# A mixture-of-experts layer: the front up to the expert tiles rebuilt, and the second layer's fold weights queued behind the second tile gather

## The chip, the cores and the metric

The kernel runs on one core of one Trainium2 chip. The metric is the device time of one execution in microseconds; the profile counts from the start of the core's span. TensorE is written PE, VectorE DVE, ScalarE ACT, GpSimd POOL, and SyncE, which issues most DMAs, SP.

## What is computed

The input x is 8 batches of 256 rows of 128 values; two layers are added to it one after the other. Cut to what matters here, the first one is

```python
# condition: one 128x128 matrix per batch, mixed from 8
w_bot = einsum('bg,got->bot', y, weight * mask)
h = einsum('bnt,bot->bno', x, w_bot) + bias
# mixture of experts over the 2048 rows, best 2 of 8
logits = h @ gate_w
top_v, top_i = top_k(logits, 2);  top_p = softmax(top_v)
expert_out = sum over the two experts of top_p * ((silu(h@Wg[e]) * (h@Wu[e])) @ Wd[e])   # 352 wide
shared = (silu(h @ Sg) * (h @ Su)) @ Sd                                                  # 176 wide
x = x + expert_out + shared
```

The second layer (a two-expert MLP by batch, attention, layer norms, a one-expert mixture whose two weight matrices w1 and w2 are multiplied together beforehand, "folded") follows and is not touched, except for when its weights are loaded.

## The kernel before, in words

Everything lies in one program per engine, each with its order written out by hand; semaphores join them. An engine works its own list strictly in order, so one late wait holds all that stands behind it.

The front, up to the first expert tile:

- `cond_weights` (line 895): four matmuls of 128x512 make the 8 mixed matrices in two PSUM banks, 32 rows of them at a time in the wrong place; 16 small copies of 32x128 on DVE (L1378) and 16 on ACT (L601) move them into `wbt`. `keep_warm` (L888) are matmuls on zeros whose result nobody reads.
- `h0_columns` (L911) makes h transposed, ACT adds the bias (L606) into `h0T`, `logits` (L882) follows, then `h0_of_tiles` (L917) turns h into rows, which ACT copies out (L611) and SP stores to DRAM as `h0_rows`.
- DVE picks the two best experts (`first_max`, L1317 to L1322), PE makes prefix sums over the rows (L945, L946), and from line 1398 DVE works out the position of every row in a list sorted by expert. With whole-number casts and bit operations it splits a position into a tile number `hi` and a place `lo`, builds one-hot tables `ohhi` (39 tiles) and `ohlo` (128 places) by comparing with step tables in fp16 (L1418, L1421), and PE multiplies them to `slot_table` (L973). DVE copies it out as `slot_tok` (L1427), the list of rows of each tile.
- Beside that runs the shared expert, 4 blocks of 512 rows in two halves of 88 columns each: `shared_gu` (L955) on PE, silu and a copy on ACT (L639, L640), the product on POOL (L478), `shared_down` (L965) on PE, a copy on ACT (L632), the sum into `xs` on POOL (L471). The last of its four blocks is multiplied down inside the tile loop.

Then comes the tile loop, 39 tiles of 128 rows. POOL gathers the rows of tile j (L490) into one of 4 buffers `xg`, PE turns them (`turn_x`, L992), DVE copies them to `xgT` (L1469), PE multiplies gate and up (L1002, L1003), ACT applies silu (L650), DVE multiplies (L1475), PE turns (L1011) and multiplies down (L1019), DVE copies to one of 4 buffers `ysb` (L1481) and SP stores it to `y_rows` (L406). Between the first tiles DVE also picks the second layer's experts (`row_first_expert`, `row_second_expert`); their choice releases SP's loads of `wk` (L395). A gather of tile j waits until tile j-4 is turned, a copy into `ysb` until the store from that buffer has landed.

All large loads stand in SP's list in one order, and one queue moves them in that order: first the condition's inputs, x, constants, the shared expert, the experts' weights `wgu` and `wd`, the four stores of `h0_rows`, then w1 and w2 (`w12in`, twice 2 MB), `wsh` and the attention's weights; then, after a wait for the second layer's choice of experts, `wk`, and the stores of the tile loop. DVE waits for `w12in` (`s_fold`) ahead of the copy of tile 0.

## Time and profile before

| | us |
|---|---|
| median of 3 runs | 407.22 (405.62 to 409.85) |
| the profiled execution | 400.91 |
| its span on the core | 399.0 |

The spans, waits and durations quoted below come from the one profiled execution. Its time is its span and 1.9 us around it. PE was busy for 343.0 us (86% of the span), DVE for 252.9, ACT for 198.6 and POOL for 191.8.

### The profile page before, as it was taken

The numbers are of one execution on the slowest core, as the hardware profiler recorded it, in microseconds if no ns is written. First come the engines' busy times: TensorE is split into PE (matmuls) and PEld (weight loads), VectorE is DVE, ScalarE is ACT, GpSimd is POOL, SyncE is SP. The second block draws the span as 40 slices with busy tenths as digits, with TensorE's granted clock in tenths as the row PEclk, the third lists the DMA queues.
The fourth block names the chain that finished last, engine by engine and source line by source line (L and its number), as shares of the span: only waits on it lengthen the run. The fifth ranks groups of instructions, "written<-read, shape, count | busy, mean of one in ns | idle before, by whom it ended". The sixth has DMA issues, their size and how long they took to land.

```text
span 399.0 us, 8554 instructions
## 1 busy us (share of the span) xinstructions
PE 343.0 (86%) x2681; PEld 270.8 (68%) x2687; DVE 252.9 (63%) x649; ACT 198.6 (50%) x420; POOL 191.8 (48%) x247
## 2 busy tenths in 40 slices
PE   7989989999999995399999999999989689887800
PEld 2646567877878893399989889899558666532300
DVE  1579375665665651287777677786478554378894
ACT  1755223434434471158767766786664531465520
POOL 0528773443433017207768668633353610158852
PEclk9999899999999999599999999999999759999865
DMA  7999407222223112153544445240810000000001
GB/s 205 354 392 417 162 22 218 60 54 66 54 54 61 39 32 65 27 167 97 159 146 123 129 145 158 92 121 2 91 16 6 4 0 0 2 2 14 19 20 53
DMA packets 24885, 38.38 MB, mean 96 GB/s; under 512 B 4163, under 2 KB 17827, under 8 KB 24211
## 3 DMA queue, kind: packets, MB, share of 16 engines
q1 hardware_dynamic: 22035, 33.01, 27.4%
q0 software_dynamic: 2272, 4.66, 4.8%
q8 instruction: 21, 0.34, 0.4%
q10 hardware_dynamic: 544, 0.26, 0.2%
q14 instruction: 13, 0.11, 0.1%
HBM read 32.21 MB, written 5.70 MB: 95 GB/s over the span
## 4 chain that ended last, share of the span: by engine, by line
PE 54%; DVE 19%; issue 6%; ACT 6%; POOL 5%; another core or an unknown queue 4%; DMA 3%; SPq 1%; DVEq 0%; ACTq 0%
PE bank L1019 6%; PE bank L1002 6%; PE bank L1003 5%; PE bank L1080 5%; PE bank L1082 5%; PE bank L1081 5%; PE bank L1011 3%; PE bank L1101 2%; PE bank L1098 2%; PE bank L1100 2%; DMA x1g<-x_rows 2%; PE bank L1051 2%; PE bank L1228 2%; PE bank L1258 1%
## 5 line engine op out<-in xcount | busy, mean ns | idle before, releaser
L1080 PE MATMUL bank<-x1T_hi,w_hi 128*128 128x256 f32 x192 | 56.4, 294 | 11.7 <-DVE x1T_lo L1554 11.7
L490 POOL DMA_INDIRECT xg<-h_rows,slot_tok x39 | 37.2, 954 | 45.5 <-PE bank L992 41.8
L1082 PE MATMUL bank<-x1T_hi,w_lo 128*128 128x256 f32 x192 | 55.1, 287 | 0.0
L1081 PE MATMUL bank<-x1T_lo,w_hi 128*128 128x256 f32 x192 | 55.1, 287 | 0.0
L1566 DVE TENSOR_TENSOR hb_lo<-bank,hb_hi 128x512 fp32r<-128x512 f32 x48 | 33.2, 691 | 25.7 <-ACT hb_hi L718 22.1
L507 POOL DMA_INDIRECT yg<-y_rows,pos_u x32 | 34.2, 1068 | 26.1 <-DMA y_rows<-ysb 17.4
L1080 PEld LDWEIGHTS bank<-x1T_hi,w_hi 128*128 128x128 f32 x192 | 37.6, 196 | 13.2 <-issue 10.3
L650 ACT ACTIVATE prod<-bank 128x352 f32<-128x352 f32 x39 | 18.1, 464 | 54.5 <-PE bank L1003 54.5
L718 ACT ACTIVATE hb_hi<-bank 128x512 fp32r<-128x512 f32 x48 | 28.7, 599 | 26.7 <-DVE bank L1584 13.6
L1081 PEld LDWEIGHTS bank<-x1T_lo,w_hi 128*128 128x128 f32 x192 | 37.7, 196 | 0.0
L1082 PEld LDWEIGHTS bank<-x1T_hi,w_lo 128*128 128x128 f32 x192 | 37.6, 196 | 0.0
L1258 PE MATMUL bank<-wbt,cw 128*128 128x512 f32 x64 | 31.1, 631 | 5.6 <-DVE acts L1752 5.6
L515 POOL TENSOR_TENSOR w_lo<-wk,w_hi 128x1024 fp32r<-128x1024 f32 x7 | 16.9, 2413 | 39.4 <-ACT w_hi L684 39.4
L1019 PE MATMUL bank<-wd,prod 128*128 x234 | 32.5, 276 | 0.0
L690 ACT ACTIVATE acts<-bank 128x512 f32<-128x512 f32 x48 | 28.6, 595 | 6.7 <-PE bank L1082 3.8
L1469 DVE COPY xgT<-bank 128x128 f32<-128x128 f32 x39 | 11.4, 292 | 32.1 <-PE bank L992 26.4
L1002 PE MATMUL bank<-wgu,xgT 128*128 x78 | 29.9, 465 | 1.3 <-DVE xgT L1469 1.3
L1003 PE MATMUL bank<-wgu,xgT 128*128 x78 | 29.4, 459 | 0.0
L1019 PEld LDWEIGHTS bank<-wd,prod 128*128 128x128 f32 x234 | 29.2, 192 | 0.2
L1098 PE MATMUL bank<-hb_hi,d_hi 128*128 128x256 f32 x96 | 27.7, 288 | 1.6 <-DVE hb_lo L1566 1.5
L1258 PEld LDWEIGHTS bank<-wbt,cw 128*128 128x128 f32 x64 | 12.1, 199 | 22.3 <-issue 12.1
L1100 PE MATMUL bank<-hb_lo,d_hi 128*128 128x256 f32 x96 | 27.2, 283 | 0.0
(266 smaller groups left out, 825.4 us busy)
## 6 DMA issues: line engine op xcount, KB each, us to landing
wk<-in_wexp SPq DMA_DIRECT2D x16, 512.0 KB, 3.5
w12in<-in_w SPq DMA_DIRECT2D x2, 2048.0 KB
wk<-in_wexp SPq DMA_DIRECT2D x16, 256.0 KB
wgu<-in_wgu SPq DMA_DIRECT2D x1, 2816.0 KB, 15.9
y_rows<-ysb SPq DMA_DIRECT2D x39, 64.0 KB
wd<-in_wd SPq DMA_DIRECT2D x1, 1536.0 KB, 14.2
xT<-in_xT SPq DMA_DIRECT2D x1, 1024.0 KB, 6.4
h_rows<-h0r SPq DMA_DIRECT2D x4, 256.0 KB, 7.1
```

Of the source, the lines that this page charges most:

```text
L490: nc.gpsimd.indirect_dma_start(out=xg[:, j % 4, :], out_offset=None, in_=h0_rows, in_offset=bass.IndirectOffsetOnAxis(ap=slot_tok[:, j:j + ...
L507: nc.gpsimd.indirect_dma_start(out=yg[:, b % 2, i, k, :], out_offset=None, in_=y_rows, in_offset=bass.IndirectOffsetOnAxis(ap=pos_u[:, k, ...
L1002: mm(bank[2 * r][:, 0:F0], xgT[:, r], wgu[:, bass.ds(e * (2 * F0), F0)], start=True, stop=True)
L1003: mm(bank[2 * r + 1][:, 0:F0], xgT[:, r], wgu[:, bass.ds(e * (2 * F0) + F0, F0)], start=True, stop=True).then_inc(s_G, 1)
L1019: last = mm(bank[down_bank(j)][:, 0:P], hidT[:, r, P * c:P * c + P], wd[:, bass.ds(e, 1), c, :].rearrange("p a d -> p (a d)"), start=(c == ...
L1080: mm(o, w_hi[k][:, a:a + P], x1T_hi[:, par], start=True, stop=False)
L1081: mm(o, w_hi[k][:, a:a + P], x1T_lo[:, par], start=False, stop=False)
L1082: last = mm(o, w_lo[k][:, a:a + P], x1T_hi[:, par], start=False, stop=True)
L1098: mm(o, d_hi[k][:, a:a + P], hb_hi[:, hh % 2, n], start=(hh == 0 and c == 0), stop=False, skip_group_check=True)
L1100: mm(o, d_hi[k][:, a:a + P], hb_lo[:, hh % 2, n], start=False, stop=False, skip_group_check=True)
L1258: last = mm(bank[2 * (g % 4) + i][:], y1T[:, g], W12[:, 512 * i:512 * i + 512], start=True, stop=True)
L1566: v.tensor_tensor(hb_lo[:, hh % 2], hid_bank[hh % 2][:], hb_hi[:, hh % 2].bitcast(F32), ALU.subtract).then_inc(s_hlo, 1)
```

## The change

- The mask of the condition is issued from ACT's queue instead of SP's, so x moves up in SP's list. `cond_weights` becomes 64 matmuls of 32 weight columns and 128 moving columns that write each piece where it belongs; four copies of 128x256 replace the 32 small ones. `keep_warm` behind them is issued twice. `h0_columns` uses four banks, and DVE takes two of the four bias additions.
- Rounding by adding and subtracting a large number replaces the casts and bit operations; `hi`, `lo` and the cumulated counts (`ends`) stay in PSUM as fp32. The tables compare fp16 steps with these. `ohlo` is built in four pieces, first all places for the first 16 columns, then for the others; the table's product goes in two halves into bank 5. The multiplication of `ohhi` with the row numbers goes from DVE to POOL. The counting of each tile's expert (`cmp`, `ecnt`) stands ahead of the wait for the table.
- The shared expert's 176 columns are cut into 128 and 48: three matmuls of 512 columns a block instead of four. POOL multiplies blocks 0 and 1, DVE blocks 2 and 3, there straight from PSUM, without ACT's second copy.
- PE's order: gate and up of three blocks, the first down, gate and up of the fourth block, the table, then the second and third down (before: the table stood ahead of the fourth block's gate and up).
- SP waits until the gather of tile 1 has landed before it issues `w12in` and all behind it. DVE's wait for `s_fold` goes behind the first six tiles.

```diff
-SC = FS // 2
+FA, FB = 128, 48
+SG_COLS = 2 * FA + 64 + FB
+TO_TILE = 1.5 * 2.0 ** 30
...
+        shared_bank = [(0, 1, 2) if blk % 2 == 0 else (3, 6, 7) for blk in range(NB)]
...
-            sp.dma_start(condk[:], condk_d).then_inc(s_cw, 16)
+            sp.dma_start(condk[:], condk_d).then_inc(s_condk, 16)
             sp.dma_start(cw[:, 0].rearrange("p e d -> p (e d)"), cw_d).then_inc(s_cw, 16)
-            for i in range(4):
-                sp.dma_start(cmask[SUBT * i:SUBT * i + SUBT], cmask_d).then_inc(s_cw, 16)
             sp.dma_start(xT[:], xT_d).then_inc(s_xT, 16)
-            sp.dma_start(cbias[:], cbias_d).then_inc(s_cond, 16)
-            sp.dma_start(gate_w[:], gate_d).then_inc(s_gate, 16)
+            sp.dma_start(cbias[:], cbias_d).then_inc(s_xT, 16)
+            sp.dma_start(gate_w[:], gate_d).then_inc(s_xT, 16)
             sp.dma_start(const[:], const_d).then_inc(s_const, 16)
...
+            sp.wait_ge(s_xg[1], 16)
             sp.dma_start(w12in[:, 0], w1_d).then_inc(s_fold, 16)
...
+            shared_rows = (slice(0, FA), slice(64, 64 + FB))
             def shared_product(n):
                 pool.wait_ge(s_ssl, n + 1)
                 pool.wait_ge(s_ssu, n + 1)
...
-            for n in range(6):
+                if n > 0:
+                    pool.wait_ge(s_sact, n)
+                r = shared_rows[n % 2]
+                nc.gpsimd.tensor_tensor(sact[r, n // 2, n % 2], sgl[r, n % 2], sul[r, n % 2], ALU.mult).then_inc(s_sact, 1)
+            for n in range(4):
                 shared_product(n)
-                if n in (3, 5):
-                    shared_xs(n // 2 - 1)
+            pool.wait_ge(s_sact, 4)
+            pool.wait_ge(s_onehot, 1)
+            nc.gpsimd.tensor_tensor(ohhi[:], ohhi[:], token_h[:].rearrange("p k t -> p (k t)").unsqueeze(1).broadcast_to(
+                [P, SLOT_TILES, 2 * NT]), ALU.mult).then_inc(s_ohx, 1)
+            shared_xs(0)
             pool.wait_ge(s_h0st, 16 * NB)
             pool.wait_ge(s_slots, 1)
...
-                if j == 3:
-                    shared_product(6)
-                    shared_product(7)
-                if j in (4, 5):
-                    shared_xs(NB - 2 if j == 4 else NB - 1)
+                if j in (3, 4, 5):
+                    shared_xs(j - 2)
...
+            for i in range(4):
+                act.dma_start(cmask[SUBT * i:SUBT * i + SUBT], cmask_d).then_inc(s_cw, 16)
...
+            act.wait_ge(s_wp, 2)
+            for i in range(2):
+                nc.scalar.activation(wbt[:, 4 + 2 * i:6 + 2 * i].rearrange("p b d -> p (b d)"), bank[7][:, N * i:N * i + N],
+                                     ACT.Copy).then_inc(s_wba, 1)
+            act.wait_ge(s_xT, 48)
+            for blk in (0, 2):
...
+            def shared_silu(n):
                 act.wait_ge(s_sgp, n + 1)
-                if n >= 2:
+                if 2 <= n < 6:
                     act.wait_ge(s_sact, n - 1)
...
-                if n == 3:
-                    act.wait_ge(s_h0st, 16 * NB)
-                if n % 2 and n > 1:
-                    shared_down_copy(n // 2 - 1)
+                if n >= 6:
+                    act.wait_ge(s_sactv, n - 5)
+                gate, up, rest = shared_bank[n // 2]
+                if n % 2 == 0:
+                    nc.scalar.activation(sgl[:, 0], bank[gate][:], ACT.Silu).then_inc(s_ssl, 1)
+                else:
+                    nc.scalar.activation(sgl[64:64 + FB, 1], bank[rest][0:FB, :], ACT.Silu).then_inc(s_ssl, 1)
...
+            for n in range(6):
+                shared_silu(n)
+            act.wait_ge(s_h0st, 16 * NB)
+            shared_down_copy(0)
+            shared_down_copy(1)
+            shared_silu(6)
+            shared_silu(7)
+            shared_down_copy(2)
...
-                        ins = mm(bank[6 + half][:], kron[:, P * (2 * i + half):P * (2 * i + half) + P], cwm[:, i],
-                                 start=(i == 0), stop=(i == 1))
+                        for b in range(4):
+                            for a in range(0, P, SUBT):
+                                ins = mm(bank[6 + half][a:a + SUBT, P * b:P * b + P],
+                                         kron[:, P * (2 * i + half) + SUBT * b:P * (2 * i + half) + SUBT * b + SUBT],
+                                         cwm[:, i, 4 * a:4 * a + P], start=(i == 0 and b == 0), stop=(i == 1), skip_group_check=True)
                         if i == 1:
                             ins.then_inc(s_wp, 1)
             def h0_columns(blk):
-                pe.wait_ge(s_wbv, 4 * (blk + 1))
-                pe.wait_ge(s_wba, 4 * (blk + 1))
-                if blk >= 2:
-                    pe.wait_ge(s_h0, blk - 1)
+                pe.wait_ge(s_wbv if blk < 2 else s_wba, blk % 2 + 1)
...
-            keep_warm(1, bank[5], zeros)
-            pe.wait_ge(s_xT, 16)
+            keep_warm(2, bank[5], zeros)
+            pe.wait_ge(s_xT, 48)
...
+            def shared_gu(blk):
+                if blk >= 2:
+                    pe.wait_ge(s_ssl, 2 * blk - 2)
+                    pe.wait_ge(s_ssu, 2 * blk - 2)
+                gate, up, rest = shared_bank[blk]
+                columns = h0T[:, 512 * blk:512 * blk + 512]
+                mm(bank[gate][:], sgu[:, 0:FA], columns, start=True, stop=True)
+                mm(bank[up][:], sgu[:, FA:2 * FA], columns, start=True, stop=True).then_inc(s_sgp, 1)
+                mm(bank[rest][0:64 + FB, :], sgu[:, 2 * FA:SG_COLS], columns, start=True, stop=True).then_inc(s_sgp, 1)
             def shared_down(blk):
-                pe.wait_ge(s_sact, 2 * blk + 2)
+                if blk < 2:
+                    pe.wait_ge(s_sact, 2 * blk + 2)
+                else:
+                    pe.wait_ge(s_sactv, 2 * blk - 2)
                 if blk >= 1:
                     pe.wait_ge(s_sde, blk)
                 for i in range(BLK):
...
+                    mm(bank[5][:, P * i:P * i + P], sact[:, blk % 2, 0, P * i:P * i + P], sd[:, 0], start=True, stop=False)
+                    last = mm(bank[5][:, P * i:P * i + P], sact[64:64 + FB, blk % 2, 1, P * i:P * i + P], sd[64:64 + FB, 1],
+                              start=False, stop=True)
                 last.then_inc(s_sdp, 1)
...
+            def slot_table(k):
+                pe.wait_ge(s_ohx, 1)
+                pe.wait_ge(s_onehot, 2 * k + 3)
+                for i in range(NT * k, NT * k + NT):
+                    last = mm(bank[5][:, 0:SLOT_TILES], ohlo[:, :, i], ohhi[:, :, i], start=(i == 0), stop=(i == 2 * NT - 1),
+                              skip_group_check=True)
+                if k == 1:
+                    last.then_inc(s_tab, 1)
             pe.wait_ge(s_sh, 48)
-            pe.wait_ge(s_h0r, 2)
...
+            pe.wait_ge(s_h0r, 1)
+            shared_gu(0)
+            prefixes()
+            pe.wait_ge(s_h0r, NB)
+            shared_gu(1)
+            shared_gu(2)
+            shared_down(0)
+            shared_gu(3)
+            pe.wait_ge(s_sde, 1)
+            slot_table(0)
+            slot_table(1)
+            pe.wait_ge(s_slots, 1)
+            shared_down(1)
+            shared_down(2)
...
-            dve.wait_ge(s_cw, 96)
+            dve.wait_ge(s_condk, 16)
...
+            dve.wait_ge(s_cw, 80)
             for i in range(2):
                 v.tensor_tensor(cwm[:, i], raw[:, i], cmask[:], ALU.mult).then_inc(s_cwm, 1)
...
+            dve.wait_ge(s_wp, 1)
+            for i in range(2):
+                v.tensor_copy(wbt[:, 2 * i:2 * i + 2].rearrange("p b d -> p (b d)"), bank[6][:, N * i:N * i + N]).then_inc(s_wbv, 1)
+            dve.wait_ge(s_xT, 48)
+            for blk in (1, 3):
+                dve.wait_ge(s_h0p, blk + 1)
+                v.tensor_scalar(h0T[:, 512 * blk:512 * blk + 512], bank[blk][:], cbias[:, 0:1], None, ALU.add).then_inc(s_h0v, 1)
+            dve.wait_ge(s_cond, 32)
...
-            link(v.tensor_scalar(cnt[:, 0], incl[:, :, NT - 1], float(P - 1), None, ALU.add))
...
+            lo_p, hi_p, ends = bank[4][:, 0:2 * NT], bank[4][:, 2 * NT:4 * NT], bank[4][:, 4 * NT:4 * NT + E]
+            link(v.tensor_scalar(cnt[:, 0], incl[:, :, NT - 1], P / 2 - 0.5, TO_TILE, ALU.add, ALU.add))
+            link(v.tensor_scalar(cnt[:, 2], cnt[:, 0], -TO_TILE, None, ALU.add))
+            link(v.tensor_tensor_scan(ends, K("ones")[:, 0:E], cnt[:, 2], 0.0, ALU.mult, ALU.add))
...
-            link(v.tensor_copy(pos_u[:], pos[:]))
-            flat_pos = pos_u[:].rearrange("p k t -> p (k t)")
-            v.tensor_scalar(lo_i[:], flat_pos, P - 1, None, ALU.bitwise_and)
-            link(v.tensor_scalar(hi_i[:], flat_pos, P.bit_length() - 1, None, ALU.logical_shift_right))
-            v.tensor_copy(lo[:], lo_i[:])
-            link(v.tensor_copy(hi[:], hi_i[:]))
-            dve.wait_ge(s_steps, 3)
-            link(v.tensor_tensor(ohhi[:], step_h[0][:, 0:SLOT_TILES], row(hi[:], SLOT_TILES), ALU.is_equal))
-            v.tensor_tensor(ohhi[:], ohhi[:], row(token_h[:].rearrange("p k t -> p (k t)"), SLOT_TILES), ALU.mult).then_inc(s_onehot, 1)
+            flat_pos = pos[:].rearrange("p k t -> p (k t)")
+            link(v.tensor_scalar(pos_r[:], flat_pos, 0.5 - P / 2, TO_TILE, ALU.add, ALU.add))
+            link(v.tensor_scalar(hi_p, pos_r[:], -TO_TILE, 1.0 / P, ALU.add, ALU.mult))
+            link(v.scalar_tensor_tensor(out=lo_p, in0=hi_p, scalar=-float(P), in1=flat_pos, op0=ALU.mult, op1=ALU.add))
+            dve.wait_ge(s_castb, 4 + len(rowm) + 3)
+            v.tensor_tensor(ohhi[:], step_h[0][:, 0:SLOT_TILES], row(hi_p, SLOT_TILES), ALU.is_equal).then_inc(s_onehot, 1)
             for k in range(2):
-                v.tensor_tensor(ohlo[:, 64 * k:64 * k + 64], step_h[k], row(lo[:], 64), ALU.is_equal).then_inc(s_onehot, 1)
-            dve.sem_inc(s_pos, 1)
-            link(v.tensor_tensor(cmp[:], row(cnt[:, 3], SLOT_TILES), col(K("tile_start")), ALU.is_le))
+                some = slice(NT * k, NT * k + NT)
+                for half in range(2):
+                    v.tensor_tensor(ohlo[:, 64 * half:64 * half + 64, some], step_h[half][:, :, some], row(lo_p[:, some], 64),
+                                    ALU.is_equal).then_inc(s_onehot, 1)
+            link(v.tensor_tensor(cmp[:], row(ends, SLOT_TILES), col(K("tile_start")), ALU.is_le))
             link(v.tensor_reduce(ecnt[:], cmp[:], AX.X, ALU.add))
+            link(v.tensor_scalar(ecnt[:], ecnt[:], float(E - 1), None, ALU.min))
             dve.wait_ge(s_tab, 1)
...
+            v.tensor_copy(slot_tok[:], bank[5][:, 0:SLOT_TILES]).then_inc(s_slots, 1)
+            v.tensor_copy(eslot[:], ecnt[:]).then_inc(s_slots, 1)
+            v.tensor_copy(pos_u[:], pos[:]).then_inc(s_slots, 1)
+            def shared_product(n):
+                dve.wait_ge(s_ssl, n + 1)
+                dve.wait_ge(s_sdp, n // 2 - 1)
+                gate, up, rest = shared_bank[n // 2]
+                if n % 2 == 0:
+                    v.tensor_tensor(sact[:, n // 2 - 2, 0], sgl[:, 0], bank[up][:], ALU.mult).then_inc(s_sactv, 1)
+                else:
+                    r = slice(64, 64 + FB)
+                    v.tensor_tensor(sact[r, n // 2 - 2, 1], sgl[r, 1], bank[rest][r, :], ALU.mult).then_inc(s_sactv, 1)
+            shared_product(4)
+            shared_product(5)
...
             row_softmax()
+            shared_product(6)
+            shared_product(7)
...
-            dve.wait_ge(s_fold, 64)
             dve.wait_ge(s_hpad, 1)
...
+            dve.wait_ge(s_fold, 64)
             with dve.Fori(1, ROUNDS - 1) as jj:```

The first place is PE's list from its start to the rows of h (lines of each kernel's own file). Before:

```order
L888 MATMUL bank<-hid 128x512 x3
L900 MATMUL bank<-cw,acts 128x512 x4
L888 MATMUL bank<-hid 128x512
L911 MATMUL bank<-xT,wbt 128x256 x4
L882 MATMUL bank<-gate_w,h0T 128x8 x4
L911 MATMUL bank<-xT,wbt 128x256 x2
```

and in the changed kernel, where L900 is `keep_warm`, L914 the condition's matmuls, L923 the columns of h and L894 the logits:

```order
L900 MATMUL bank<-hid 128x512 x3
L914 MATMUL bank<-cw,acts 32x128 x64
L900 MATMUL bank<-hid 128x512 x2
L923 MATMUL bank<-xT,wbt 128x256 x4
L894 MATMUL bank<-gate_w,h0T 128x8 x4
L923 MATMUL bank<-xT,wbt 128x256 x2
```

The order is the same; four matmuls became 64 and one `keep_warm` two.

The second place is DVE's list from the positions to the list of the tiles' rows. Before:

```order
L1411 CAST pos_u<-pos 128x32
L1413 TENSOR_SCALAR lo_i<-pos_u 128x32
L1414 TENSOR_SCALAR hi_i<-pos_u 128x32
L1415 CAST lo<-lo_i 128x32
L1416 CAST hi<-hi_i 128x32
L1418 TENSOR_TENSOR ohhi<-wk,hi 128x1248
L1419 TENSOR_TENSOR ohhi<-ohhi,token_h 128x1248
L1421 TENSOR_TENSOR prod<-wk,lo 128x2048 x2
L1424 TENSOR_TENSOR cmp<-cnt,const 128x312
L1425 TENSOR_REDUCE ecnt<-cmp 128x39
L1427 CAST slot_tok<-bank 128x39
```

and now, where wk holds the step tables, prod is the storage of `ohlo` and bank the PSUM copies of `hi`, `lo` and `ends`:

```order
L1433 TENSOR_SCALAR pos_r<-pos 128x32
L1434 TENSOR_SCALAR bank<-pos_r 128x32
L1435 SCALAR_TENSOR_TENSOR bank<-bank,pos 128x32
L1437 TENSOR_TENSOR ohhi<-wk,bank 128x1248
L1441 TENSOR_TENSOR prod<-wk,bank 128x64x16 x4
L1443 TENSOR_TENSOR cmp<-bank,const 128x312
L1444 TENSOR_REDUCE ecnt<-cmp 128x39
L1445 TENSOR_SCALAR ecnt<-ecnt 128x39
L1447 CAST slot_tok<-bank 128x39
```

The multiplication with the row numbers left this list, and two large operations became four of half the size whose second operand lies in PSUM.

The third place is POOL's list from the shared expert's products to the gather of tile 4, with each row's waits. Before:

```order
L478 TENSOR_TENSOR acts<-sgl,cw 88x512 [waits shared_up_copied,shared_silu,shared_in]
L478 TENSOR_TENSOR acts<-sgl,cw 88x512 [waits shared_up_copied,shared_silu] x3
L471 TENSOR_TENSOR xs<-h0r,xs 128x512 [waits shared_down_copied]
L478 TENSOR_TENSOR acts<-sgl,cw 88x512 [waits shared_down,shared_up_copied,shared_silu] x2
L490 DMA xg<-h_rows,slot_tok 128x128 [waits slots_ready,h0_rows_stored]
L490 DMA xg<-h_rows,slot_tok 128x128 x3
L490 DMA xg<-h_rows,slot_tok 128x128 [waits xg_turned]
```

and now:

```order
L479 TENSOR_TENSOR acts<-sgl,cw 128x512 [waits shared_up_copied,shared_silu,shared_in]
L479 TENSOR_TENSOR acts<-sgl,cw 48x512 [waits shared_act,shared_up_copied,shared_silu]
L485 TENSOR_TENSOR ohhi<-ohhi,token_h 128x1248 [waits onehots_ready,shared_act]
L469 TENSOR_TENSOR xs<-h0r,xs 128x512 [waits shared_down_copied]
L494 DMA xg<-h_rows,slot_tok 128x128 [waits slots_ready,h0_rows_stored]
L494 DMA xg<-h_rows,slot_tok 128x128 x3
L494 DMA xg<-h_rows,slot_tok 128x128 [waits xg_turned]
```

Four products instead of six stand ahead of the gathers, the multiplication with the row numbers behind them, and no product between the gathers any more.

## Rows read from the trace of the kernel before

**Rows 1.** The chain of work that ended last, by time: start, length, what.

```profile
31.02 1.92 DVE ohhi L1418
...
34.65 4.50 DVE prod L1421 x2
39.15 2.78 DVE cmp L1424
...
42.47 0.20 DVE slot_tok L1427
...
66.05 0.59 PE bank L1002 x2
...
68.34 0.59 PE bank L1002 x2
```

**Rows 2.** Timeline, the front: start, length, engine, line, operation, idle before.

```profile
1.49 5.23 PE L888 MATMUL bank<-hid 128*128 128x512 f32 x6 [1.49 <-POOL hid L453]
...
6.43 0.69 DVE L1367 TENSOR_TENSOR acts<-condk 128x512 f32<-128x512 f32 x1 [6.43 <-DMA acts<-in_cmask]
...
7.87 3.67 PE L900 MATMUL bank<-cw,acts 128*128 128x512 f32 x8 [1.15 <-DVE cw L1372]
...
15.07 1.03 PE L882 MATMUL bank<-gate_w,h0T 128*128 128x8 f32 x8 [0.67 <-ACT h0T L606]
```

**Rows 3.** Timeline, DVE beside POOL while positions are worked out.

```profile
25.58 0.42 DVE L1398 TENSOR_TENSOR_SCAN incl<-const,bank 128x128 f32<-128x128 f32 x1 [0.54 <-PE bank L946]
...
27.85 2.50 POOL L478 TENSOR_TENSOR acts<-sgl,cw 88x512 f32<-88x512 f32 x2 [9.69 <-ACT cw L640]
...
28.33 0.29 DVE L1409 TENSOR_TENSOR t<-oh,bank 128x128 f32<-128x128 f32 x1
...
29.61 0.78 DVE L1411 CAST pos_u<-pos 128x32 uint32<-128x32 f32 x1
```

**Rows 4.** Groups by form: busy us, mean ns of one, idle before.

```profile
L1173 PE MATMUL bank<-w12in,h0T 128*32 128x128 f32 x128 | 4.3, 276 | 0.9 <-issue 0.8
...
L973 PE MATMUL bank<-ohhi,prod 128*128 128x39 f16 x32 | 2.4, 246 | 0.7 <-DVE prod L1421 0.7
```

**Rows 5.** Groups by form, POOL and DVE.

```profile
L515 POOL TENSOR_TENSOR w_lo<-wk,w_hi 128x1024 fp32r<-128x1024 f32 x7 | 16.9, 2413 | 39.4 <-ACT w_hi L684 39.4
...
L1372 DVE TENSOR_TENSOR cw<-cw,acts 128x512 f32<-128x512 f32 x2 | 1.3, 684 | 0.0
```

**Rows 6.** Timeline, from the table to the first tiles.

```profile
43.54 1.17 POOL L490 DMA_INDIRECT xg<-h_rows,slot_tok  x1 [1.96 <-DVE slot_tok L1427]
...
46.11 1.95 PE L965 MATMUL bank<-sd,acts 88*128 88x128 f32 x16
...
48.10 0.60 ACT L632 ACTIVATE h0r<-bank 128x512 f32<-128x512 f32 x1 [0.71 <-PE bank L965]
...
48.76 0.27 PE L992 MATMUL bank<-const,xg 128*128 128x128 f32 x1
...
57.22 0.27 PE L992 MATMUL bank<-const,xg 128*128 128x128 f32 x1
...
59.14 2.66 SPq L395 DMA_DIRECT2D wk<-in_wexp  x4
...
68.48 0.29 DVE L1481 COPY ysb<-bank 128x128 f32<-128x128 f32 x1
```

**Rows 7.** Busy time by stretch: PE, PEld, DVE, ACT, POOL, PEclk, DMA share, GB/s.

```profile
30.00:40.00 10.00, 9.26 (x56) 6.13 (x55) 9.86 (x10) 5.28 (x10) 8.54 (x6) 1.00 1.04 416
...
42.00:44.00 2.00, 2.00 (x4) 0.58 (x3) 1.63 (x7) 0.00 (x0) 0.46 (x1) 0.53 0.84 284
```

**Rows 8.** Timeline, a gather into idle queues later in the program and its reader.

```profile
149.10 0.95 POOL L507 DMA_INDIRECT yg<-y_rows,pos_u  x1 [0.30 <-issue]
...
151.71 0.35 DVE L1546 SCALAR_TENSOR_TENSOR half<-yg,pk,xs 128x128 f32<-128x128 f32 x1 [4.11 <-DMA yg<-y_rows,pos_u]
```

**Rows 9.** The page's queues: packets, MB, share of 16 engines' span.

```profile
q0 software_dynamic: 2272, 4.66, 4.8%
```

More of the change, by code:

```diff
@@ L156, in block_kernel @@
         pos = sb("pos", [P, 2, NT])
[L157 to L158 removed]
+        pos_r = sb("pos_r", [P, 2 * NT])
         token_h = sb("token_h", [P, 2, NT], F16)
[L160 to L162 removed]
         pos_u = sb("pos_u", [P, 2, NT], U32)
@@ L935, in _ @@
             pe.wait_ge(s_const, 16)
-            mm(bank[4][:, 480:480 + E], ident, K("iota")[:, 0:E], start=True, stop=True).then_inc(s_iota, 1)
+            mm(bank[4][:, 480:480 + E], ident, K("iota")[:, 0:E], start=True, stop=True).then_inc(s_lgp, 1)
             for blk in range(NB):
@@ L1021, in down @@
                 last.then_inc(s_D, 1)
-            pe.wait_ge(s_h0r, NB)
-            keep_warm(1, bank[7], const)
+            keep_warm(1, bank[4], const)
             pe.wait_ge(s_exp0, 32)
-            pe.wait_ge(s_experts, 1)
+            pe.wait_ge(s_slots, 2)
             pe.wait_ge(s_ssl, 2 * NB)
-            pe.wait_ge(s_ssu, 2 * NB)
+            pe.wait_ge(s_sactv, NB)
             turn_x(0, 0, False, 1)
```

118 lines of the change are left out of this document (31 added, 87 removed).

## The prediction

> **What bounds the kernel now.** I read the chain of work that ended last first. Up to 49 us it changes engine at every step; from there to the end of the tiles it is PE alone, one tile each 2.29 us (the same matmul at 66.05 and 68.34, [rows 1]), and 39 tiles at that pace are 89 us. So what the front saves or loses moves the start of the tiles, and everything behind them by as much, as long as the tiles stay bound by PE. The landmark to follow is PE's turn of tile 0 at 48.76 [rows 6].
>
> Inside the front the chain shows where time goes. The tables start at 31.02 and `ohlo` ends at 39.15, 8.13 us for operations that should be short; then `cmp` takes 2.78 us for 312 elements, and `slot_tok` is written from 42.47 to 42.67 [rows 1]. The timeline says why. From 27.85 to 30.35 POOL multiplies in SBUF; meanwhile DVE's t<-oh,bank, with one operand in PSUM, takes its usual 0.29 us, but the small cast `pos_u`, SBUF to SBUF, begun at 29.61, takes 0.78 and ends at 30.39, as POOL's does [rows 3]. DVE operations of that kind wait here until POOL's operation is over; one with a PSUM operand does not. From 42.67 to 48.76 PE still has shared-expert work ahead of tile 0, at half clock for a while: granted 0.53 between 42 and 44 [rows 7].
>
> **The change part by part.** Durations are of the profiled execution, 400.91 us.
>
> *Condition.* PE cannot begin before its own warm-up matmuls end at 1.49 + 5.23 = 6.72; before, it began at 7.87, because the mask, issued late by SP, held DVE until 6.43 [rows 2]. With the mask from ACT's queue and the mixer built beforehand I take 6.72 (bounds: 6.72, or 1.2 later if the mask lands that much behind x, which now goes beside it). The 64 small matmuls are not in this stretch, but the attention has the same form: 128 records (64 matmuls of 128 weight rows, 32 columns, 128 moving columns, fp32) in 4.3 us busy [rows 4], against 3.67 for the four large ones [rows 2]. So they end at 11.0. Two `keep_warm` of 0.9 (3.67 / 4) follow, under which the four wide copies hide, then the columns of two blocks, 1.8: logits at 14.6 instead of 15.07. **Gain 0.4.** The older logits waited for ACT's small copies; that wait is replaced by the second `keep_warm`, so removing 32 small copies itself brings nearly nothing. If they ran without overlap, 64 at 0.23 (a quarter of 0.9) would be 14.7 us and the loss 10; the attention's row excludes that.
>
> The Skill speaks against this step. The Trainium skill, "TensorE: Matmul & The Clock Gate", section "Back-to-back issue gap", states about 62 ns of sequencer work for each matmul instruction where hardware decoding is off; by that, 128 records would be 7.9 us, and this step 3.6 us dearer. The attention's row shows 34 ns a record, and the measurement decides.
>
> *Positions.* DVE's stretch from 25.58 to 29.61 loses two links of about 0.2 each (nearest row: `slot_tok`, 0.20 [rows 1, 3]) and PE's third shared matmul delays the prefixes by some 0.3: the positions stand at 29.05. `pos_r` is again SBUF to SBUF and finds POOL in its second product (27.5 to 30.0), so 30.15; two more links, 30.55. *Tables.* DVE's slope is (684 - 290) / 384 = 1.03 ns an element, with 0.16 fixed [rows 3, 5]: `ohhi` 1.45 and four pieces of 1024 at 1.21, in all 6.3. They are slower than a free fp16 pass, but wait for nobody: they end at 36.85 instead of 39.15.
>
> *The multiplication on POOL* stands behind four products of 1.25 (27.5 to 32.5) and behind `ohhi` at 32.0. POOL takes 2.36 ns an element for 1024 [rows 5], so 2.9 us: 35.4, hidden under DVE's last two pieces. No row has fp16 multiplication on POOL; bounds are nothing and twice that, 5.9 us, to 38.4. *Table.* 32 matmuls are 2.4 us busy [rows 4], half now hides under the pieces; the rest ends at 37.9, while DVE does `cmp` (PSUM operand, 0.5), `ecnt` and the minimum beside it. `slot_tok` at 38.1 instead of 42.67. **Gain so far 4.6**, most of it waits for POOL and `cmp` out of the way.
>
> *From the table to tile 0.* PE: second down 1.95, ACT's copy 0.7 (0.60 and the hand-over), third down 1.95, `keep_warm` 0.9 [rows 2, 6]: 43.6. The gather is not what binds: POOL's first began 0.87 after `slot_tok` and took 1.17 [rows 6], and a gather in idle queues was readable 151.71 - 150.05 = 1.7 us after POOL was done with it [rows 8], so 41.8. DVE's four products (0.68 each [rows 5]) hide under PE's downs. Turn of tile 0 at 43.6: **gain 5.1.** Before, a block's gate and up, one down and the `keep_warm` stood here; it is PE's own work on both sides.
>
> *Clock.* Before, the half-clock stretch followed the table's narrow matmuls and the pause ahead of them. The table and two short waits are still there. I allow 0.5 us; bounds are 0 and 3 (two downs of 1.95 and a `keep_warm` at half speed, less what the weight loads hide).
>
> *Fold weights.* The gather of tile 1 ends on POOL at 41.4 and lands at 43.05; SP then issues `w12in`, `wsh` and the attention's weights, 5.3 MB, at 416 GB/s [rows 7] 12.7 us, from about 44 to 57. DVE's moved wait comes at about 61: hidden by 4 us. But `wk` and the stores of the tile loop stand behind in the same list. Before, from the issue of `wk` at 59.14 to the copy of tile 4 at 68.48, which needs the first store landed, were 9.3 us without a stall on that store [rows 6]. Now `wk` is moved no earlier than 57, so the first store lands at 65 at the latest, and the copy of tile 4 is due at 68.48 - 5.1 = 63.4: a wait of 0 to 1.7, of which PE has about half hidden. I take 0.1 to 0.5 as part of an allowance.
>
> Sum: 5.1 - 0.5 (clock) - 0.1 (first store, other shifts) = 4.5, so 396.4 against 400.91. The runs shown have a median 6.3 us above the profiled execution; I carry the difference over unchanged: 407.22 - 4.5 = **402.7 us**. About 1% (4.1 us) is what a measurement of this kernel can tell from no change.
>
> **Rivals.**
>
> *Slow clock on the shared downs.* If PE falls to its 1.2 GHz level after the table and stays there to tile 0, the price is 3.0, gain 1.5 to 2: 405.5. For it: granted 0.53 at just this place before [rows 7]. Against: the turn of tile 0 and the matmuls around it ran at full clock once PE was busy again, and PE now comes to the table from an unbroken stretch.
>
> *POOL's multiplication is dear.* At 5.9 us the whole table's 2.4 stands behind 38.4; `slot_tok` near 41, gain 1.8: 405.4. For it: nothing measured in fp16; against: the rate of the other POOL rows.
>
> *The gathers starve behind the fold weights (slower side).* Tiles 2 to 6 are now gathered while 5.3 MB and then `wk` flow in another queue. The gather of tile 3 ends on POOL near 43.9 and is turned at 57.22 - 5.1 = 52.1 [rows 6]; it decides from 8 us of delay on. If a gather got through only when SP's queue runs dry, near 63.5 with `wk`, PE would stand still for 11.4 us: net 6.9 slower, 414. For it: before, no tile was gathered against such a load. Against: `wk` overlapped gathers without a stall, and with 39 tile gathers and 32 later ones (8 batches of 4), one is only 2272 / 71 = 32 packets, two an engine [rows 9].
> The Trainium skill, "DMA: Bandwidth & Descriptors", section "Queues, rings and completion order", states that each DMA engine takes turns between queues packet by packet. By that each gather waits for about two rows of `w12in` an engine (16 KB at 26 GB/s, 0.63 us each), some 1.3 us, far under the 8; no row shows a landing under load.
>
> *The clock and POOL as forecast, but the small matmuls cost 62 ns* (the page's rule above): 3.6 of the gain go: 406.3.
>
> **How the numbers follow.** Forecast 0.52 (own range 401 to 404.5), slow clock 0.21, POOL 0.12, starving gathers 0.12, small matmuls 0.03. Faster by over 1%: the forecast but for its upper edge, 0.50. Within 1%: that edge, clock, POOL, small matmuls and the mild end of starving, 0.39. Slower by over 1%: 0.11. The range is 399.0 (all allowances unused, the first tiles' waits for POOL gone too, and 1.5 us of spread between runs) to 408.5 (the two same-side rivals together, plus that spread); starving lies outside it.
>
> **What would show it.** Right: logits near 14.6, `ohlo` pieces of 1.2 us each beside a busy POOL, `slot_tok` near 38, turn of tile 0 near 43.6, 2.29 us a tile from there, and the end of the tiles earlier by what tile 0 is. Wrong: the condition's matmuls above 5 us; POOL's multiplication above 4.5 us, with the table waiting for POOL; a granted clock near 0.5 between 38 and 44; PE waiting for a gather or DVE for a store between 50 and 66.

## The result: slower by about 2%, and the profile after

The changed kernel takes 410.35 us (median of 42 runs, 405.69 to 416.88) where the kernel before, on the same chips, takes 407.61 (42 runs, 396.03 to 410.98). Runs of either kernel fall into a faster and a slower group (over 1.5% above its fastest run); the ratio, 1.022 with a 95% interval of 1.019 to 1.025, and the medians of the experiments are of the faster group, here 400.3 us before (13 of 42 runs) and 408.9 us now (25 of 42). The forecast was 402.7 us, with a range of 399.0 to 408.5: the sign was wrong, and the result lies outside the range.

The profiled execution of the changed kernel took 413.2 us, a second profile of the same kernel (run e4 below) 405.46 us. The first shows where the clock fell; what the change costs is counted in the second. First the chain of work that ended last in the first of the two, which answers to [rows 1, 2, 6]; columns are start, length, what:

```profile
2.10 6.25 DMA acts<-in_cmask
...
9.21 5.37 PE bank L914 x128
...
18.22 1.04 PE bank L894 x8
...
24.72 3.51 PE bank L929 x16
...
39.83 4.54 DVE prod L1441 x4
...
45.87 0.21 DVE slot_tok L1447
...
51.22 0.61 ACT h0r L629
...
57.79 2.00 PE bank L900 x2
59.80 0.23 PE bank L1014
```

L914 are the small matmuls of the condition, L894 the logits, L929 the turning of the rows, L900 `keep_warm`, L1014 the turn of tile 0. The chain opens with the mask's transfer: TensorE begins the condition at 9.21 (before 7.87), the logits at 18.22 (15.07), `slot_tok` is written at 45.87 (42.47), and the turn of tile 0 stands at 59.6 where it stood at 48.76. Of the 10.8 us lost there, 3.1 were lost by the logits; the positions and tables gave nothing back on balance; and 13.5 us pass between `slot_tok` written and tile 0 where 6.1 did. (Such stretches are counted from the end of `slot_tok` throughout.)

Busy time by stretch (columns as in [rows 7]) shows the clock. Read the column before the last two:

```profile
10.00:12.00 2.00, 2.00 (x45) 2.00 (x41) 0.00 (x0) 0.00 (x0) 1.46 (x5) 0.50 0.34 124
24.00:30.00 6.00, 6.00 (x23) 4.97 (x23) 3.56 (x13) 3.52 (x7) 0.00 (x0) 0.50 0.93 338
48.00:64.00 16.00, 14.21 (x35) 8.19 (x33) 2.41 (x7) 2.74 (x5) 6.71 (x8) 0.50 0.80 300
```

TensorE ran at its lower level, 1.2 GHz, three times in the front, the last time for all of 48 to 64 us, of which it was busy for 14.21.

Now the second profile of the same kernel. Granted 1.00 throughout its first 44 us, it shows what the new instructions cost when the clock is out of the way. TensorE's timeline (start, length, engine, line, ..., idle before), then DVE's `slot_tok` and POOL's multiplication, then two stretches:

```profile
9.35 3.70 PE L914 MATMUL bank<-cw,acts 128*32 128x128 f32 x128 [2.36 <-DVE cw L1394]
...
34.37 0.49 PE L979 MATMUL bank<-sd,acts 48*128 48x128 f32 x2
34.79 0.49 PE L978 MATMUL bank<-sd,acts 128*128 128x128 f32 x2
35.21 0.48 PE L979 MATMUL bank<-sd,acts 48*128 48x128 f32 x2
...
39.13 2.35 PE L988 MATMUL bank<-ohhi,prod 128*128 128x39 f16 x32
41.84 0.49 PE L978 MATMUL bank<-sd,acts 128*128 128x128 f32 x2 [0.36 <-DVE slot_tok L1447]
...
46.02 0.77 PE L978 MATMUL bank<-sd,acts 128*128 128x128 f32 x2 [0.78 <-ACT h0r L629]
46.72 0.79 PE L979 MATMUL bank<-sd,acts 48*128 48x128 f32 x2
...
51.78 2.07 PE L900 MATMUL bank<-const 128*128 128x512 f32 x2
53.65 0.42 PE L1014 MATMUL bank<-const,xg 128*128 128x128 f32 x1
```

```profile
33.99 4.60 DVE L1441 TENSOR_TENSOR prod<-wk,bank 128x1024 f16<-128x1024 f16 x4
...
41.59 0.20 DVE L1447 CAST slot_tok<-bank 128x39 uint32<-128x39 f32 x1 [1.87 <-PE bank L988]
```

```profile
35.03 2.55 POOL L485 TENSOR_TENSOR ohhi<-ohhi,token_h 128x1248 f16<-128x1248 f16 x1
```

```profile
41.84:45.20 3.36, 3.36 (x16) 2.37 (x16) 2.05 (x7) 0.00 (x0) 2.11 (x2) 0.99 0.07 20
...
46.00:51.80 5.80, 5.78 (x17) 4.00 (x17) 1.38 (x2) 0.96 (x2) 2.54 (x3) 0.50 0.78 242
```

Inside a shared down (L978 is its part of 128 contracted rows, L979 that of 48) a matmul begins every 0.42 us, at a granted clock of 0.99 to 1.00. Eight of them are the 3.36 us of the first stretch; before, eight matmuls of 88 rows took 1.95 [rows 6]. The second down, at half clock, takes 5.8. And DVE, whose tables are done at 38.6, sits idle for 1.87 us ahead of `slot_tok`: the table's matmuls begin only at 39.13, because a slow down and the last gate and up stand ahead of them on TensorE.

Against the profile before, e4 has `slot_tok` 0.9 us earlier. It then takes 11.9 us to the turn of tile 0 for 6.1, and from there 11.7 us to the turn of tile 3 for 8.5; the last of the 39 tiles is turned at 145.85 for 138.14, 7.7 us late. Behind that turn the program is the same, and yet its length is 260.9 us in the profile before, 257.8 in e4, and 255.5 to 260.9 over all profiles, with half-clock stretches of changing length between 160 and 190, 310 and 350, and behind 370 us. So of the time of a single profile some 5 us say nothing about the change, and kernels are compared below by the turn of the last tile too.

### The profile page after: what moved, and what is told of

Same layout as the page of the kernel before. It is cut to its first block, busy times and chain, and to the rows that moved or that the text cites. A ratio compares the mean times of both kernels' runs of the same rounds, so it can differ in the third digit from the quotient of the medians.

```text
span 411.4 us, 8742 instructions
## 1 busy us (share of the span) xinstructions
PE 354.6 (86%) x2795; PEld 281.4 (68%) x2801; DVE 247.8 (60%) x639; ACT 192.1 (47%) x400; POOL 186.5 (45%) x244
## 3 DMA queue, kind: packets, MB, share of 16 engines
q0 software_dynamic: 2272, 4.66, 4.5%
## 4 chain that ended last, share of the span: by engine, by line
PE 62%; DVE 17%; issue 7%; ACT 4%; POOL 4%; another core or an unknown queue 2%; DMA 2%; ACTq 0%; DVEq 0%
PE bank L1041 6%; PE bank L1024 6%; PE bank L1025 6%; PE bank L1101 5%; PE bank L1103 5%; PE bank L1102 5%; PE bank L1033 3%; PE bank L1122 2%; PE bank L900 2%; PE bank L1119 2%; PE bank L1121 2%; PE bank L1170 2%; PE bank L979 2%; PE bank L978 2%
## 5 line engine op out<-in xcount | busy, mean ns | idle before, releaser
L494 POOL DMA_INDIRECT xg<-h_rows,slot_tok x39 | 37.2, 953 | 54.3 <-PE bank L1014 49.8
L1279 PE MATMUL bank<-wbt,cw 128*128 128x512 f32 x64 | 29.4, 602 | 7.3 <-DVE acts L1786 7.3
L516 POOL TENSOR_TENSOR w_lo<-wk,w_hi 128x1024 fp32r<-128x1024 f32 x7 | 16.9, 2414 | 39.7 <-ACT w_hi L696 39.7
L1024 PE MATMUL bank<-wgu,xgT 128*128 x78 | 30.6, 475 | 1.1 <-DVE xgT L1501 1.0
L1025 PE MATMUL bank<-wgu,xgT 128*128 x78 | 30.1, 468 | 0.0
```

The costliest lines, as they stand in the source:

```text
L494: nc.gpsimd.indirect_dma_start(out=xg[:, j % 4, :], out_offset=None, in_=h0_rows, in_offset=bass.IndirectOffsetOnAxis(ap=slot_tok[:, j:j + ...
L1024: mm(bank[2 * r][:, 0:F0], xgT[:, r], wgu[:, bass.ds(e * (2 * F0), F0)], start=True, stop=True)
L1025: mm(bank[2 * r + 1][:, 0:F0], xgT[:, r], wgu[:, bass.ds(e * (2 * F0) + F0, F0)], start=True, stop=True).then_inc(s_G, 1)
L1279: last = mm(bank[2 * (g % 4) + i][:], y1T[:, g], W12[:, 512 * i:512 * i + 512], start=True, stop=True)
```

## The experiments

e1 to e4 ran on one chip, e5 to e8 on a second, e9 to e12 on a third, each beside runs of the kernel before, whose medians there were 400.3, 397.9 and 401.7. Medians are compared on one chip only. The ratios that the expectations quote for earlier runs are those known when they were written.

**e1: the kernel before, with the fold weights' delay alone.** SP's wait and DVE's moved wait are put into the kernel before:

```
+            sp.wait_ge(s_xg[1], 16)
             sp.dma_start(w12in[:, 0], w1_d).then_inc(s_fold, 16)
...
-            dve.wait_ge(s_fold, 64)
...
+            dve.wait_ge(s_fold, 64)
             with dve.Fori(1, ROUNDS - 1) as jj:
```

> The kernel before, with only the fold weights' loads and VectorE's wait for them moved as in the change. Theory (the loss sits in TensorE's front: slow shared downs and half clock): ratio to the kernel before 0.995 to 1.005, turn of tile 0 near 48.8 us, no tile waiting for a gather. Rival (the loss comes from the delayed loads): ratio 1.02 or more, with the 12 us lost behind 50 us.

Measured: median 404.1 against 400.3, ratio 1.010 (1.004 to 1.016); over all runs of both the medians are 404.1 and 403.5. The ratio is above what I expected, and the turn of tile 0 came at 57.5. But `slot_tok` was already some 7 us late in this profile, which ran at half clock between 16 and 29 us, ahead of the first delayed load, and again from 47 to 53. From 57 to 100 us its view of waits names a single wait for a transfer, 0.6 us of DVE for a store of `y_rows`. So it is no loss of 8 to 12 us, and no starving; whether the delay costs a little, this run does not settle (e12 asks again).

**e2: the changed kernel without SP's wait, the front alone.** One line, `sp.wait_ge(s_xg[1], 16)`, is taken out.

> The changed kernel without SP's wait for the second tile's gather: the front alone. Theory (front): ratio 1.02 to 1.03 as for the whole change, half clock again after the slot table, turn of tile 0 near 59 us. Rival (delayed loads, or their absence while DMA engines are idle from 31 to 49 us): ratio 1.00 or below, turn of tile 0 near 49 us or earlier.

Measured: 410.2, beside 407.0 for the changed kernel and 400.3 for the kernel before on the same chip. Tile 0 is turned at 55.2 (expected near 59), and from `slot_tok` to the turn of the last tile pass 104.1 us, as in e4: the delay is not the loss. Half clock from about 47 to 60 comes here too, although the DMA engines were busy just before:

```profile
30.00:44.00 14.00, 12.88 (x67) 7.59 (x66) 11.68 (x23) 5.96 (x11) 8.84 (x6) 1.00 1.00 383
```

**e3: the shared downs, grouped by height.**

```
                 for i in range(BLK):
-                    mm(bank[5][:, P * i:P * i + P], sact[:, blk % 2, 0, P * i:P * i + P], sd[:, 0], start=True, stop=False)
+                    mm(bank[5][:, P * i:P * i + P], sact[:, blk % 2, 0, P * i:P * i + P], sd[:, 0], start=(i == 0), stop=False,
+                       skip_group_check=True)
+                for i in range(BLK):
                     last = mm(bank[5][:, P * i:P * i + P], sact[64:64 + FB, blk % 2, 1, P * i:P * i + P], sd[64:64 + FB, 1],
-                              start=False, stop=True)
+                              start=False, stop=True, skip_group_check=True)
```

> The changed kernel, with each shared down's four matmuls of 128 contracted rows first and the four of 48 rows behind them, in place of alternating. In the changed kernel a down takes 3.3 us at a granted clock of 1.00, 0.42 a matmul, against 1.95 before. Theory (each change between 128 and 48 rows costs TensorE the overlap of the weight load): a down near 2.2 us at full clock, two of them on the path to tile 0 and one in the tiles: 3 to 4 us less than the changed kernel, more if the half clock shrinks with it. Rival (the 48-row matmul itself is slow, or only the clock matters): a down stays at 3.3, and the time within 1 us of the changed kernel.

Measured: 401.0, 6.0 us less than the changed kernel on the same chip (407.0) and level with the kernel before there (400.3). The same matmuls and weights, in another order, at full clock (timeline of TensorE and its weight loads):

```profile
35.64 1.05 PE L978 MATMUL bank<-sd,acts 128*128 128x128 f32 x8
35.65 0.86 PEld L978 LDWEIGHTS bank<-sd,acts 128*128 128x128 f32 x7 [0.24 <-issue]
36.63 0.96 PEld L981 LDWEIGHTS bank<-sd,acts 48*128 48x128 f32 x8
36.63 1.16 PE L981 MATMUL bank<-sd,acts 48*128 48x128 f32 x8
```

A down is 2.1 us for 3.36: 0.26 a matmul. The kernel before also wrote one PSUM region twice in a row, with 88 rows both times, at 0.24 a matmul; so what costs is the change between the two kinds, not the order of the writes. The two kinds differ in height (128 and 48 rows) and in their first partition (0 and 64); which of the two matters no run separates. The half clock did not go: granted 0.50 from 46 to 58. I had expected 3 to 4 us, and from `slot_tok` to the turn of the last tile e3 takes 100.8 us for 104.1 in e4, 3.3 less. Tile 0, at 53.8, is no earlier than in e4 all the same: this execution ran at half clock near 12 and 25 us, and `slot_tok` came 1.9 us later. So the spans of the two profiles, 400.0 and 403.6, lie 3.6 apart as expected only by luck: 1.3 of it stand ahead of the turn of the last tile. Why the medians lie 6.0 apart is not traced to rows beyond the 3.3.

**e4 and e9: the changed kernel again.**

> The changed kernel unchanged, for an undisturbed profile beside the others. All theories: ratio about 1.02. If the half clock is the changed kernel's own, its stretches near 10, 23 to 30 and 47 to 64 us are there again; if they belong to the one disturbed run that was profiled, the turn of tile 0 comes near 53 us.

> The changed kernel unchanged, on the same chip as the next three, as their yardstick. Ratio to the kernel before 1.012 to 1.025.

Measured: 407.0 for e4 (409.0 over its four runs), with tile 0 at 53.65, near the 53 of its second case; and 412.5 for e9, ratio 1.027 (1.021 to 1.032), just above what I expected. Five of e9's six runs lie above 411.6, where the 42 runs have their median at 410.35, so e9 is a high yardstick. Of the three profiles of this kernel, two show half clock near 10 and near 24 to 27 us, e4 neither; all three show it behind the slot table, from 44 to 47 us on, for 13 us and more. That stretch is the kernel's own, the earlier ones come and go.

**e5 and e10: the mask's loads back in SP's queue,** on top of the grouped downs (e5) and alone (e10).

```
             sp.dma_start(cw[:, 0].rearrange("p e d -> p (e d)"), cw_d).then_inc(s_cw, 16)
+            for i in range(4):
+                sp.dma_start(cmask[SUBT * i:SUBT * i + SUBT], cmask_d).then_inc(s_cw, 16)
...
-            for i in range(4):
-                act.dma_start(cmask[SUBT * i:SUBT * i + SUBT], cmask_d).then_inc(s_cw, 16)
```

> The run with grouped downs (401.0 us on its chip, ratio 0.989), with the four mask loads back at their old place in SP's queue. There TensorE's first small matmul waited for the mask until 9.45 us, against 7.13 to 7.87 in two runs with the mask in SP's queue. Theory (the mask in ACT's queue costs 1.5 us, and the pause of 2.4 us in TensorE can bring the half clock near 10 us): first small matmul near 7.5 to 8, 1.5 to 3 us less than the grouped run, ratio 0.980 to 0.986. Rival (the loads are bound by their sum, the order in the queues does not matter): start above 9, ratio unchanged.

> The changed kernel with the mask's loads back in SP's queue, nothing else. Theory (mask 2 us later, and with it the half clock near 10 us): first small matmul at 7.1, slot_tok near 39.5 to 40 (41.6 to 45.9 in the changed kernel, 38.1 forecast), 2 to 4 us less than the changed kernel on this chip. Rival (what starts earlier waits later, at the shared downs): within 1 us of it.

Measured: e5 395.7, ratio 0.996 (0.991 to 1.001), where I had expected 0.980 to 0.986, with the grouped run on another chip; e10 408.0, ratio 1.017 (1.011 to 1.023), 4.5 us below e9 on its chip. e5's timeline of TensorE, then of DVE:

```profile
7.10 3.70 PE L913 MATMUL bank<-cw,acts 128*32 128x128 f32 x128 [0.21 <-DVE cw L1395]
```

```profile
37.86 0.47 DVE L1444 TENSOR_TENSOR cmp<-bank,const 128x312 f32<-128x312 f32 x1
...
39.46 0.20 DVE L1448 CAST slot_tok<-bank 128x39 uint32<-128x39 f32 x1 [0.40 <-PE bank L989]
```

The small matmuls begin at 7.10, 6.97 in e10, instead of 9.35 in e4, and `slot_tok` comes at 39.5, 39.2 in e10. In e10, whose downs still alternate, DVE waits 1.87 us ahead of it for TensorE; in e5, with grouped downs, 0.40. e10's turn of tile 0 is at 51.7, 12.3 us behind `slot_tok`: the rest of the loss stands there untouched. The last tile is turned at 143.55, 2.3 us ahead of e4; more than that of the 4.5 the rows do not show.

**e6: grouped, fold weights early.** SP's wait is taken out of e3's kernel.

> The run with grouped downs, without SP's wait for the second tile's gather: the fold weights load early, as before the change. Theory (the delay only shifts loads that nobody waits for): same within 1.5 us, ratio 0.985 to 0.993. Rival (the delayed loads take bandwidth from the first gathers or stores and cost 2 us and more): ratio 0.984 or below. Second rival (the early loads collide with the small loads and stores of the front): 1 to 2 us slower.

Measured: 402.8, ratio 1.014 (1.006 to 1.022), on another chip than e3. Nothing follows from the medians; but from `slot_tok` to the turn of the last tile pass 100.9 us, 100.8 in e3. e12 asks again on one chip.

**e7 and e8: what stands around the slot table,** both with grouped downs; e7 moves `shared_gu(3)` only, e8 is:

```
             shared_down(0)
-            shared_gu(3)
-            pe.wait_ge(s_sde, 1)
+            shared_down(1)
+            pe.wait_ge(s_sde, 2)
             slot_table(0)
             slot_table(1)
+            shared_gu(3)
             pe.wait_ge(s_slots, 1)
-            shared_down(1)
             shared_down(2)
```

> The run with grouped downs, with the last block's gate and up matmuls (2.6 us of 512-column matmuls) behind the slot table in place of ahead of it. Grouped, TensorE was at half clock from 44.3 to 58.0 us. Theory (the clock falls where narrow matmuls and short waits follow one another, table and downs, and wide matmuls between them hold it): the half-clock stretch shrinks to 3 to 7 us as in the kernel before, the turn of tile 0 at 50 to 52 us for 53.8 although 2.2 us of work moved onto this path, time 1 to 3 us less than grouped. Rival (the fall is not moved by what stands there): half clock for 10 us and more, time 2 to 4 us more than grouped.

> As the run with the last gate and up behind the table, and the second shared down ahead of the table: behind it stand only gate and up, one down and the warm-up matmuls, as in the kernel before. Theory (path and clock): turn of tile 0 within 6.5 us of slot_tok (6.1 in the kernel before, 10.2 grouped), so near 50 us or earlier, half clock of at most 7 us, 3 to 6 us less than grouped. Rival (the clock falls whatever follows the table): turn of tile 0 8 us and more behind slot_tok, time within 1.5 us of grouped.

Measured: e7 402.9, ratio 1.014 (1.007 to 1.021); e8 399.3, ratio 1.004 (0.999 to 1.008). Busy time by stretch in e7, then in e8:

```profile
42.00:49.00 7.00, 6.38 (x32) 3.61 (x31) 4.49 (x12) 0.00 (x0) 3.22 (x4) 0.54 0.05 16
```

```profile
44.00:46.00 2.00, 2.00 (x3) 0.67 (x2) 1.87 (x7) 0.00 (x0) 1.16 (x1) 0.50 0.00 0
46.00:48.00 2.00, 2.00 (x8) 1.12 (x7) 0.57 (x2) 0.84 (x2) 1.44 (x2) 0.90 0.13 43
```

With 512-column matmuls behind the table the half clock is over at 49 and 46 us, after 6 to 7 us, where grouped alone held it until 58: as expected. In e7 `slot_tok` to tile 0 (55.55, where I expected 50 to 52) takes 10.7 us all the same, 10.1 grouped, since 2.6 us of work came onto this path; the 1 to 3 us that I expected from it did not come. In e8 it is 6.7, near the 6.1 of before, and to the turn of the last tile 96.0, 4.8 less than grouped. Order and clock change together here; the runs do not part them.

**e11 and e12: the three mended together** (grouped downs, e8's order, mask in SP's queue), and the same with the fold weights early.

> Grouped downs, second down ahead of the table with the last gate and up behind it, and the mask in SP's queue, together. Theory (the three add up): slot_tok near 39.5, turn of tile 0 near 46.5, 10 to 13 us less than the changed kernel and 2 to 5 us less than the kernel before, ratio 0.985 to 0.995. Rival (they share one cause, the half clock behind the table, which chance moves): ratio 1.00 or above.

> As the three mended together, without SP's wait for the second tile's gather: what the delayed fold weights alone are worth, on one chip. Theory (the delay costs and brings nothing): medians within 1.5 us of each other. Rival (the delay costs what the kernel before with the delay showed, 1.0%): this run 3 to 5 us faster. Second rival (the delay helps, the early loads collide with stores and loads of the front): this run 1.5 to 3 us slower.

Measured: e11 398.6 (all runs 397.69 to 399.76), ratio 0.993 (0.989 to 0.997); e12 396.7 (all runs 394.24 to 400.45), ratio 0.989 (0.981 to 0.996). e11 is 13.9 us below e9, the changed kernel on the same chip, and 3.0 below the kernel before (401.7). TensorE's timeline from the table to tile 0 in e11, then DVE's `slot_tok`:

```profile
38.89 2.39 PE L989 MATMUL bank<-ohhi,prod 128*128 128x39 f16 x32 [0.69 <-ACT h0r L628]
41.10 2.03 PE L965 MATMUL bank<-h0T,sgu 128*128 128x512 f32 x2
...
45.76 1.05 PE L977 MATMUL bank<-sd,acts 128*128 128x128 f32 x8
46.74 1.16 PE L980 MATMUL bank<-sd,acts 48*128 48x128 f32 x8
47.83 1.13 PE L899 MATMUL bank<-const 128*128 128x512 f32 x2
48.79 0.27 PE L1015 MATMUL bank<-const,xg 128*128 128x128 f32 x1
```

```profile
41.39 0.20 DVE L1448 CAST slot_tok<-bank 128x39 uint32<-128x39 f32 x1 [3.70 <-PE bank L989]
```

Tile 0 at 48.79 is no earlier than in the profile of the kernel before (48.76), and not at the 46.5 expected. The table now waits for ACT's copy of the second down, so `slot_tok` comes at 41.4, not 39.5, after DVE has idled for 3.70 us; and most of the gate and up behind the table still runs at half clock. The last tile is turned at 138.18 (138.14 before): e11 wins back what the change lost. The 3.0 us by which it beats the kernel before are not shown by rows: its profile is shorter only behind that turn (257.6 us for 260.9), where the program is the same. What it has over the kernel before on this chip is steadiness: no run of e11 or e12 is above 400.45, and five of the eleven of the kernel before are above 405. e11 and e12 lie 1.9 us apart, with intervals that overlap: the delay of the fold weights costs nothing that can be told from no change.

One stretch sums the experiments up. The turns of all tiles (count, shortest, median and longest in ns, start of the first and of the last), in the kernel before, e4, e3 and e11, and e3's `slot_tok`:

```profile
L992 PE MATMUL bank<-const,xg x39: 272/273/273, 48.8 to 138.1; 128*128 128x128 f32 x39
L1014 PE MATMUL bank<-const,xg x39: 272/273/421, 53.6 to 145.9; 128*128 128x128 f32 x39
L1016 PE MATMUL bank<-const,xg x39: 272/273/421, 53.8 to 144.5; 128*128 128x128 f32 x39
L1015 PE MATMUL bank<-const,xg x39: 272/273/273, 48.8 to 138.2; 128*128 128x128 f32 x39
```

```profile
43.54 0.20 DVE L1449 CAST slot_tok<-bank 128x39 uint32<-128x39 f32 x1 [0.40 <-PE bank L990]
```

From `slot_tok` to the turn of the last tile pass 95.5 us in the kernel before (96.7 in e1); 104.1 with the change (e4, e2, e10); 100.8 to 100.9 with the downs grouped (e3, e5, e6); 99.9 in e7; and 96.0 to 96.6 with e8's order as well (e8, e11, e12). With the change, runs of one kind agree within 0.6 us, with the fold weights late or early and the mask in either queue; the two longer executions of the changed kernel (the first profile and e9) take 105.5 and 107.1.

## Why the prediction was wrong, point by point

*From the table to tile 0: here it failed.* The step read "second down 1.95, ACT's copy 0.7 (...), third down 1.95, `keep_warm` 0.9", 5.5 us from `slot_tok`. It took 11.9 in e4 and 13.5 in the first profile. The 1.95 came from a row of 88-row matmuls [rows 6], while the change makes a down of 128 and 48 rows in turn; I took over a price across a change of shape that stood in the diff. At full clock a down measures 3.36, so two downs on the path are 2.8 dearer than forecast, and the half clock adds 2.4 on the second (5.8 - 3.36) and 1.0 on `keep_warm`: 6.2 of the 6.4 us that e4 shows too much. e3 is the test of the first part: 3.3 us back up to the last tile by reordering a down's matmuls alone. e8's order, with one down fewer behind the table and a shorter half clock, takes back 4.2 to 4.8 more; without the grouping it was not run.

*The clock.* The rival "slow clock on the shared downs" named the right place, but its price, 3.0, came from two downs of 1.95 and a `keep_warm`; the sum allowed 0.5. Measured are the 3.4 above. Half clock also outlasted the downs: between the turns of tiles 0 and 2 lie 6.0 us in e4 (53.65 to 59.66), 4.1 before, another 1.9. The argument against it, that TensorE came to the table from an unbroken stretch, did not hold it up. What sets the fall is not settled: with 512-column matmuls behind the table the half clock was over sooner (e7, e8), but in e8 and e11 it began ahead of the table.

*The tiles.* "2.29 us a tile from there" was right from tile 3 on, but the last shared down stands behind the turn of tile 2: turn of tile 0 to tile 3 is 11.7 in e4, 8.5 before, of which 1.4 is that down (3.36 for 1.95) and 1.9 the half clock just named. Neither was in the sum, whose allowance for the clock was 0.5 in all.

*Condition.* The bounds for its start were 6.72 and 1.2 later; it was 9.21 and 9.35. The mask in ACT's queue landed 6.25 us after its issue, and e5 and e10 put the price at 2.3 to 2.4 us of start. With it back, the logits begin at 14.29 in e10: forecast 14.6. The matmuls themselves were cheaper than forecast: 3.70 for 4.3 at full clock, 29 ns a record. So the rival of 62 ns a record falls. That figure is the Trainium skill's ("TensorE: Matmul & The Clock Gate", section "Back-to-back issue gap"), for hardware decoding switched off; by it, 128 records would have been 7.9 us. The 5.37 of the first profile are the same records, most of them at half clock.

*Positions, tables and POOL: right.* `pos_r` found POOL busy (1.21 us in e4, as foreseen), the four pieces of `ohlo` took 4.60, 1.15 apiece (forecast 1.21), the multiplication 2.55 (2.9), hidden under DVE's pieces (in e7 the table's first half waits 2.40 for it, but the second half then waits for DVE). With the mask mended alone, the tables end at 36.13 in e10, forecast 36.85. What I did not see is that TensorE would be late for them: `slot_tok` at 39.2 there, forecast 38.1, behind a down of 3.36 and the last gate and up.

*From the profile to the median.* "I carry the difference over unchanged" did not hold either: the rows up to the last tile lose 7.7 us, the medians of the 42 runs lie 2.7 apart.

*Fold weights: right.* Priced at 0.1; the three pairs with and without the delay (e4 and e2, e3 and e6, e11 and e12) differ by 0.3 us at most up to the last tile. The wait for the first store (0 to 1.7 by my bounds) is there in e11, 1.0 us, and absent in e12. In e4, whose tiles start 10 us later than forecast, it could not show. The rival of starving gathers falls: e4's view of waits from 50 to 80 us lists no wait for a transfer; what holds the gathers is TensorE's use of their buffers. The view of waits (columns: total, times, longest), of e11 from 48 to 100 us, then of e4:

```profile
DVE ysb L1514 <- DMA y_rows<-ysb: 1.0, 1, 1.0
```

```profile
POOL xg L494 <- PE bank L1014: 14.4, 8, 5.5
```

## What to carry to other kernels

A duration may be carried over only to an instruction of the same shape in the same company: here the price of a matmul hung on its neighbours too, so matmuls of different heights and first partitions are better put in runs of one kind than in turns. Work that is taken out of a chain shows which engine was only just in time; ask of each engine what stands ahead of the moved landmark, not only of the one that was late. A single profile is not the median: compare kernels at a landmark behind the change, with more than one profile of each. And a load moved to an idle queue may land later than in the busy one: price it by its own row, or put it back.
